# Masked attention with residual and layer norm: attention moved between maxima and scores in every fourth block, and the last row sums taken over by TensorE

## The chip, the cores and the metric

One core of a Trainium2 chip. The time is the device time of one launch in microseconds: 899.4 us as the median of three runs of the kernel before (899.29 to 900.45). The engines are named as in the profile: PE is TensorE (matmuls), PEld its weight loads, DVE is VectorE, ACT is ScalarE, POOL is GpSimd, SP issues the DMAs.

## The reference

Eight graphs of 1024 nodes with 256 features, four heads of 64, a boolean adjacency matrix as mask:

```
q, k, v = split_heads(x @ Wq), split_heads(x @ Wk), split_heads(x @ Wv)
sim  = einsum('bhid,bhjd->bhij', q, k) * 64 ** -0.5
sim  = where(adj[:, None], sim, -finfo.max)
out  = einsum('bhij,bhjd->bhid', softmax(sim), v)
x    = layernorm(x + out.merge_heads() @ Wo + bo)
```

Inputs and output are float32.

## The kernel before

A batch (graph) is worked in two passes, one for each pair of heads (`pp` 0 and 1; `s` counts the passes, 16 in all), and a pass in two halves of 512 queries (`f`). A half has four blocks; so a pass has blocks n = 0 to 7, and a block is 256 keys (two tiles `a` of 128 keys) against the 512 queries, for both heads of the pair (`h`). Scores stand transposed, keys on the partitions, so each softmax maximum has to be known beforehand: it is taken from an untransposed product four blocks ahead and added to the scores as one more matmul (`sel`, `mrow`).

The steps of a block, each engine working its part of them in the one order that `phase_order` writes down:

- `max` (n, a): PE multiplies queries by keys (L408, two matmuls), DVE adds the mask and reduces to a maximum (L573). After the fourth of the `max` units of the last block in a half DVE folds the maxima (L582).
- `s` (n, a): PE makes the scores of a tile, six matmuls on high and low parts (L373) and two that add the maximum (L379); DVE adds the mask (L556); ACT takes the exponential into `probs`, a ring of four blocks (L728). The exponentials of block n count up `p_ready`.
- `att` n-1: PE multiplies the probabilities of the block before by the values into `ot_ps` (L391, four matmuls). It waits for `p_ready` of that block.
- `mt`: PE turns the folded maxima of the next half (L415), DVE puts them into `mrow` (L588).
- POOL adds the probabilities of a half's four blocks up into `psums` (L877 for the half's first block, twice L882 for each other one); `l` is PE's product of `psums` with ones (L442), the row sums, from which ACT and POOL make the reciprocal `rsum` and DVE the normalised `ot` (L600).
- Among these stand projections of later passes (`prj`, L425), values (`v`, L434), output products (`o`, L450), statistics and scaling of the batch before.

In the blocks n = 3 and n = 7, the last of a half, all four `max` units of two matmuls come first, then both `s`, then `att`; in the other blocks it is `max`, `s`, `s`, `max`, `att`. There are 32 such last blocks, one of which (the very last) has no `max` left.

The matmul outputs other than `ot_ps` go round six PSUM banks (`BankRing`): `max` and `s` take two each, `prj`, `mt`, `v`, `o` and `l` one. `take` lets PE wait until the bank's last reader is through. In a last block the first `s` takes a bank of the `max` before and the bank of the `prj` or `v` that closed the block before; the second `s` takes the two banks of the block's own first `max`.

The end of the program (L518 on, and the other engines' last lines): the row sums of the last half are not waited for in one piece. POOL adds block 4 (L877) and block 5 (twice L882) into `psums`, DVE adds block 6 (twice L564) onto it, and PE adds `psums` and the two tiles of block 7 in PSUM, by queries in two quarters of 256 columns (L528, L530, L536). After that come `ot` and the last three output products (L450 x24), residual, statistics and stores. The output of the first half's first tiles (L450 x8) and one half of the last `att` stand ahead of the sums.

Of the kernel before, what the change touches and what calls it, by code (L numbers as in the profile page):

```python
# [9 lines left out]
ALU = mybir.AluOpType  # L10
# [4 lines left out]
HALF = 512  # L15
# [11 lines left out]
def phase_order(pp, first=False, last=False):  # L27

    extra = {
        0: {0: [("prj", (0, 2))], 1: [("o", 0)], 2: [("v", 3)], 3: [("prj", (1, 2))], 4: [("o", 1)], 5: [("o", 2)],
            6: [("prj", (2, 2)), ("conv", 0)], 7: [("prj", (3, 2))]},
        1: {0: [("prj", (0, 2)), ("dev", 0)], 1: [("o", 3)], 2: [("prj", (1, 2)), ("conv", 1)], 3: [("prj", (2, 2)), ("scale", 0)],
            4: [("prj", (3, 2)), ("scale", 2), ("dev", 1)], 5: [("v", 0), ("conv", 2)], 6: [("v", 1), ("scale", 4)],
            7: [("v", 2), ("scale", 6), ("conv", 3)]},
    }[pp]
    after = {0: {0: [("norm", 0)], 4: [("norm", 1)], 5: [("st", 0)], 6: [("st", 1)], 7: [("agg", 0)]},
             1: {0: [("norm", 0)], 1: [("st", 2)], 2: [("st", 3)], 4: [("norm", 1), ("agg", 1)]}}[pp]  # L40
    if first:

        extra = {0: [("v", 1), ("conv", 3)], 1: [("v", 2)], 2: [("v", 3)], 3: [("prj", (0, 2))], 4: [("prj", (1, 2))],
                 6: [("prj", (2, 2)), ("conv", 0)], 7: [("prj", (3, 2))]}
        after = {}
    if last:

        extra = {0: {1: [("o", 0)], 2: [("v", 3)], 4: [("o", 1)], 5: [("o", 2)], 6: [("o", 3)], 7: [("dev", 0)]},
                 1: {2: [("dev", 1), ("scale", 0)], 3: [("scale", 2)], 4: [("scale", 4)], 5: [("scale", 6)]}}[pp]
        after = {0: {0: [("norm", 0)], 4: [("norm", 1)], 5: [("st", 0)], 6: [("st", 1), ("agg", 0)], 7: [("st", 2)]},  # L50
                 1: {0: [("norm", 0)], 1: [("st", 3), ("agg", 1)], 4: [("norm", 1)]}}[pp]
    blocks = []
    for n in range(8):
        order = [("mt", 0)] if first and n == 0 else []
        if n % 4 == 3:
            order += [("max", (n, 0)), ("max", (n, 1)), ("s", (n, 0)), ("s", (n, 1))]
        else:
            order += [("max", (n, 0)), ("s", (n, 0)), ("s", (n, 1)), ("max", (n, 1))]
        order += [("att", n - 1)] if n else [("att_before", 7)]
        if n % 4 == 3:  # L60
            order.append(("mt", n // 4 + 1))
        order += after.get(n, [])
        if n % 4 == 1:
            order.append(("l", 0 if n > 4 else 1))
        blocks.append(order + extra.get(n, []))
    return blocks
# [51 lines left out]
def masked_attention_residual_norm(nc, xt, x, adj, adjt, wq, wk, wv, wo, bo, out):  # L118
    B, N, D = x.shape
    H = 4  # L120
    DH = D // H
    PAIRS = H // 2
    T = N // P
    KT = D // P
    SCALE = DH ** -0.5
    RING = 4
# [10 lines left out]
    with ExitStack() as ctx:  # L137
# [66 lines left out]
        def n_unit(s, n, a, h):  # L204
            return s * 32 + (4 * n + 2 * a + h + 1)
# [7 lines left out]
        def n_half(s, f):  # L213
            return s * 2 + (f + 1)

        def n_sum(s, n):
            return s * 14 + (n // 4) * 7 + (n % 4) * 2 + 1
# [135 lines left out]
        def _(pe):  # L353
            ring = BankRing(all_banks)

            def take(kind, idx, b, pp):
                banks = []
                for bank, before in ring.take(kind, idx, b, pp):
                    if before is not None:
                        pe.wait_ge(*bank_free(*before))  # L360
                    banks.append(bank)
                return banks
# [152 lines left out]
            drive(body)  # L515

            end = 2 * B - 1  # L518
            pe.wait_ge(S["n_done"], n_half(end, 0))
            bank, = take("o", 0, B, 0)  # L520
            output(0, bank)
            banks = [take("l", 1, B, 0)[0], take("l", 1, B, 0)[0]]
            attend_tile(end, T - 1, 0)
            pe.wait_ge(S["sum_done"], n_sum(end, T - 2))
            for c in range(2):
                qs = slice(c * HALF // 2, (c + 1) * HALF // 2)
                for h in range(2):
                    nc.tensor.matmul(banks[c][h * DH:(h + 1) * DH, 0:HALF // 2], ones[:], psums[:, h, 1, qs], start=True, stop=False)  # L528
                for h in range(2):
                    nc.tensor.matmul(banks[c][h * DH:(h + 1) * DH, 0:HALF // 2], ones[:], probs[(T - 1) % RING][:, h, 0, qs],  # L530
                                     start=False, stop=False)
            pe.wait_ge(S["p_ready"], n_unit(end, T - 1, 1, 1))
            for c in range(2):
                qs = slice(c * HALF // 2, (c + 1) * HALF // 2)
                for h in range(2):
                    last = nc.tensor.matmul(banks[c][h * DH:(h + 1) * DH, 0:HALF // 2], ones[:], probs[(T - 1) % RING][:, h, 1, qs],  # L536
                                            start=False, stop=True)
                last.then_inc(S["l_full"], 1)
            attend_tile(end, T - 1, 1).then_inc(S["pv_done"], 1)
# [7 lines left out]
        def _(dve):  # L547
            ring = BankRing(all_banks)

            def mask(s, n, a, banks):  # L550
# [3 lines left out]
                for h in range(2):  # L554
                    dve.wait_ge(S["st_full"], n_unit(s, n, a, h))
                    nc.vector.scalar_tensor_tensor(out=banks[h][:], in0=mask_t[:, j, f * HALF:(f + 1) * HALF], scalar=-1.0, in1=banks[h][:],  # L556
                                                   op0=ALU.add, op1=ALU.add).then_inc(S["masked"], 1)

            def sum_block(n):

                for a in range(2):
                    dve.wait_ge(S["p_ready"], n_unit(2 * B - 1, n, a, 1))
                    dve.wait_ge(S["sum_done"], n_sum(2 * B - 1, n - 1) + a)
                    nc.vector.tensor_tensor(out=psums[:, :, 1], in0=psums[:, :, 1], in1=probs[n % RING][:, :, a],  # L564
                                            op=ALU.add).then_inc(S["sum_done"], 1)

            def maxima(s, i, a, banks):
                if a == 0:
# [69 lines left out]
            def body(b, par, first, last):  # L638
                for pp in range(2):
                    s = b * 2 + pp  # L640
                    for kind, idx in steps_of(b, pp):
                        if not present(kind, idx, pp, first, last):
                            ring.skip(kind)
                            continue
                        banks = [bank for bank, _ in ring.take(kind, idx, b, pp)] if kind in BANKS_OF else []
                        if kind == "s":
                            if last and pp == 1 and idx == (7, 0):
                                normalise(s, 0)
                            mask(s, *idx, banks)
                            if last and pp == 1 and idx == (7, 1):  # L650
                                sum_block(6)
                        elif kind == "max":
                            maxima(*max_of(s, idx[0]), idx[1], banks)
                        elif kind == "mt":
                            rows(s, idx, banks[0])
                        elif kind == "norm":
                            normalise(s - 1, idx)
                        elif kind == "o":
                            residual(b - 1, idx, banks[0])
                        elif kind == "st":  # L660
                            statistics(b - 1, idx)
                        elif kind == "agg":
                            aggregate(b - 1, slice(idx * T // 2, (idx + 1) * T // 2))
# [173 lines left out]
        def _(pool):  # L837
# [73 lines left out]
            def body(b, par, first, last):  # L911
                for pp in range(2):
                    s = b * 2 + pp
                    for n, block in enumerate(blocks_of(b, pp)):
                        if (pp, n) == (1, 0 if last else 2) and not first:
                            deviation(b - 1, 0)
                        if (pp, n) == (1, 3 if last else 5) and not first:
                            deviation(b - 1, 1)
                        if not (last and pp == 1 and n > 5):
                            sum_block(s, n)  # L920
                        for kind, idx in block:
                            if kind == "prj" and present(kind, idx, pp, first, last):
                                low_part(s + idx[1], idx[0])
                        if n == 0 and s > 0:
                            exact_reciprocal(s - 1, 1)
                        if n == 4:
                            exact_reciprocal(s, 0)
                        if (pp, n) == (0, 3) and not first:
                            add_bias(b - 1, 1)
                        if (pp, n) == (1, 7):  # L930
                            add_bias(b, 0)
                if last:
                    add_bias(b, 1)
# [35 lines left out]
```

## Time and profile before

| | |
|---|---|
| median of three runs | 899.4 us |
| profiled execution, its own time | 899.79 us |
| its span from first to last instruction | 897.4 us |
| PE busy | 859.7 us (96%) |
| POOL, DVE, ACT busy | 774.3, 751.9, 533.2 us (86%, 84%, 59%) |
| granted TensorE clock over the span | 0.993 |

### The profile page before, as it was taken

The page shows a single profiled execution, that of the slowest core. Times are in us where ns is not written, and L with a number is a line of the kernel's source. Part 1 is how long each engine was busy: PE and PEld are TensorE (multiplying, and loading weights), DVE is VectorE, ACT ScalarE, POOL GpSimd, SP SyncE. Part 2 cuts the span into 40 slices and gives each one's busy share as a digit, 9 for nine tenths or more (in the row PEclk, how much of TensorE's full clock was granted, in tenths as well). Part 3 has the DMA queues.
Part 4 walks back from the last instruction along what each step waited for, and adds up shares of the span by engine and source line. Part 5 has one row for each costly group of instructions (what it writes and reads, how often), then busy time and mean ns, then how long its engine had stood idle before and what let it go on. Part 6 is the DMA issues. An engine that isn't in the chain of part 4 may idle for free.

```text
span 897.4 us, 15613 instructions
## 1 busy us (share of the span) xinstructions
PE 859.7 (96%) x5414; PEld 433.4 (48%) x5414; DVE 751.9 (84%) x1846; ACT 533.2 (59%) x895; POOL 774.3 (86%) x512
## 2 busy tenths in 40 slices
PE   8999999999999999999999999999999999999865
PEld 3544455445454445444455445445455445554432
DVE  5788878988888978888888988888878988899955
ACT  5656664557645676466764667555774557644542
POOL 3569998889998899988998989988989889998891
PEclk9999999999999999999999999999999999999997
DMA  6101030001500024000330003300042001200021
GB/s 194 60 24 37 12 118 24 13 2 42 158 25 12 2 71 129 25 12 1 107 95 24 13 1 124 101 1 12 25 134 66 12 1 57 86 1 1 24 71 47
DMA packets 40540, 44.11 MB, mean 49 GB/s; under 512 B 1936, under 2 KB 36368, under 8 KB 40464
## 3 DMA queue, kind: packets, MB, share of 16 engines
q1 hardware_dynamic: 39920, 42.87, 15.0%
q8 instruction: 44, 0.72, 0.3%
q10 hardware_dynamic: 544, 0.26, 0.1%
q14 instruction: 32, 0.26, 0.1%
HBM read 34.73 MB, written 8.39 MB: 48 GB/s over the span
## 4 chain that ended last, share of the span: by engine, by line
PE 88%; DVE 4%; POOL 3%; ACT 2%; issue 2%; POOLq 0%; DVEq 0%; ACTq 0%
PE ot_ps L391 24%; PE ps L373 20%; PE ps L425 12%; PE ps L408 9%; PE ps L434 6%; PE ps L379 6%; PE ps L450 5%; PE ps L442 3%; POOL psums L882 2%; DVE ps L573 2%; DVE ps L556 1%; DVE psums L564 1%; PE ps L415 1%; ACT probs L728 0%; PE ps L490 0%
## 5 line engine op out<-in xcount | busy, mean ns | idle before, releaser
L882 POOL TENSOR_TENSOR psums<-psums,probs 128x1024 f32<-128x1024 f32 x188 | 446.9, 2377 | 24.6 <-ACT probs L728 5.6
L728 ACT ACTIVATE probs<-ps 128x512 f32<-128x512 f32 x512 | 292.7, 597 | 222.6 <-DVE ps L556 222.1
L573 DVE CUSTOM_DVE_ANT_0 ps<-ps,mask_n 128x512 f32<-128x512 f32 x512 | 342.2, 717 | 90.9 <-PE ps L408 82.8
L556 DVE SCALAR_TENSOR_TENSOR ps<-mask_t,ps 128x512 f32<-128x512 uint8 x512 | 321.1, 696 | 7.3 <-PE ps L379 7.1
L391 PE MATMUL ot_ps<-probs,v_sb 128*64 128x512 f32 x1024 | 248.1, 605 | 0.0
L373 PE MATMUL ps<-staged 64*128 64x512 f32 x1536 | 231.6, 403 | 14.2 <-DVE mx L573 8.8
L373 PEld LDWEIGHTS ps<-staged 64*128 64x128 f32 x1536 | 145.1, 185 | 67.1 <-DVE mx L573 29.3
L408 PE MATMUL ps<-staged 64*128 64x512 f32 x512 | 115.5, 460 | 3.1 <-ACT staged L739 1.5
L391 PEld LDWEIGHTS ot_ps<-probs,v_sb 128*64 128x64 f32 x1024 | 62.2, 136 | 113.4 <-issue 113.2
L379 PE MATMUL ps<-mrow,sel 64*128 64x512 f32 x512 | 106.0, 393 | 0.0
L408 PEld LDWEIGHTS ps<-staged 64*128 64x128 f32 x512 | 48.4, 184 | 98.3 <-issue 49.6
L868 POOL TENSOR_TENSOR staged<-plain,staged 128x512 fp32r<-128x512 f32 x64 | 82.2, 1284 | 15.5 <-ACT plain L747 15.4
L852 POOL TENSOR_TENSOR sums<-sums,rsum 128x512 f32<-128x512 f32 (+1 forms) x32 | 40.9, 1277 | 55.6 <-ACT rsum L733 55.5
L877 POOL TENSOR_TENSOR psums<-probs 128x1024 f32<-128x1024 f32 x32 | 76.0, 2375 | 4.1 <-ACT probs L728 4.1
L739 ACT ACTIVATE staged<-ps 128x512 fp32r<-128x512 f32 x64 | 38.3, 599 | 67.5 <-PE ps L425 67.5
L573 DVE DVE_READ_ACCUMULATOR2_ANT mx<- 128x1 f32 x512 | 72.9, 142 | 0.0
L434 PE MATMUL ps<-wv,xt_sb 128*64 128x256 f32 x512 | 60.7, 379 | 0.6 <-ACT probs L728 0.6
L719 ACT ACTIVATE mask_n<-adj_u 128x2048 bf16<-128x2048 uint8 x32 | 61.1, 1910 | 0.0
L450 PE MATMUL ps<-wo,ot 128*64 128x256 f32 x512 | 60.5, 379 | 0.0
L425 PE MATMUL ps<-xt_sb,wq 128*64 128x512 f32 x256 | 60.5, 593 | 0.0
L425 PE MATMUL ps<-xt_sb,wk 128*64 128x512 f32 x256 | 60.5, 593 | 0.0
L379 PEld LDWEIGHTS ps<-mrow,sel 64*128 64x128 f32 x512 | 52.2, 184 | 7.2
(68 smaller groups left out, 596.9 us busy)
## 6 DMA issues: line engine op xcount, KB each, us to landing
adj_u<-in_adj_dram SPq DMA_DIRECT2D x32, 256.0 KB, 4.3
mask_t<-in_adjt_dram SPq DMA_DIRECT2D x32, 256.0 KB, 4.2
y<-in_x_dram SPq DMA_DIRECT2D x16, 512.0 KB, 3.8
xt_sb<-in_xt_dram SPq DMA_DIRECT2D x15, 512.0 KB, 3.6
out_dram<-y SPq DMA_DIRECT2D x15, 512.0 KB, 2.9
xt_sb<-in_xt_dram SPq DMA_DIRECT2D x2, 256.0 KB, 3.4
out_dram<-y SPq DMA_DIRECT2D x2, 256.0 KB, 3.0
wv<-in_wv_dram SPq DMA_DIRECT2D x1, 256.0 KB, 6.3
```

The costliest lines, as they stand in the source:

```text
L373: nc.tensor.matmul(banks[h][:], keys[own, js], queries[own, fs], start=keys is hi[r][1] and queries is hi[r][0], stop=False)
L379: nc.tensor.matmul(banks[h][:], sel[own], mrow[own], start=False, stop=True).then_inc(S["st_full"], 1)
L391: last = nc.tensor.matmul(ot_ps[h * DH:(h + 1) * DH, f], v_sb[:, j, c:c + DH], probs[n % RING][:, h, a], start=(j == 0), stop=(j == T - 1))
L408: nc.tensor.matmul(banks[h][:], hi[r][0][own, i * P:(i + 1) * P], hi[r][1][own, a * HALF:(a + 1) * HALF], start=True, stop=True).then_inc( ...
L425: last = nc.tensor.matmul(bank[half], w_sb[which][:, kt, pp * P + half.start:pp * P + half.stop], xt_sb[:, kt, f * HALF:(f + 1) * HALF], s ...
L434: last = nc.tensor.matmul(bank[half, t * D:(t + 1) * D], xt_sb[:, kt, j * P + half.start:j * P + half.stop], w_sb[2][:, kt, :], start=(kt ...
L450: last = nc.tensor.matmul(bank[half, t * D:(t + 1) * D], ot[:, kt, i * P + half.start:i * P + half.stop], w_sb[3][:, kt, :], start=(kt == ...
L556: nc.vector.scalar_tensor_tensor(out=banks[h][:], in0=mask_t[:, j, f * HALF:(f + 1) * HALF], scalar=-1.0, in1=banks[h][:], op0=ALU.add, op ...
L573: nc.vector.tensor_tensor_reduce(out=banks[h][:], in0=banks[h][:], in1=mask_n[:, i, a * HALF:(a + 1) * HALF], scale=1.0, scalar=-3.0e38, o ...
L728: nc.scalar.activation(probs[n % RING][:, h, a], banks[h][:], ACT.Exp, scale=SCALE * BIG).then_inc(S["p_ready"], 1)
L868: nc.gpsimd.tensor_tensor(out=lo[s % 3][which][:, fs], in0=plain[:, which, fs], in1=hi[s % 3][which][:, fs].bitcast(F32), op=ALU.subtract) ...
L882: nc.gpsimd.tensor_tensor(out=psums[:, :, f], in0=psums[:, :, f], in1=both[:, :, a], op=ALU.add).then_inc(S["sum_done"], 1)
```

## The change

Two edits. In `phase_order` the step `att` n-1 of blocks 3 and 7 is put between the `max` steps and the `s` steps; the `mt` that followed `att` now follows the second `s`. Nothing is added or left out there, and DVE, ACT and POOL meet the same steps in the same order as before. In the last half, whose blocks have no `max`, the step stands in block 7 directly behind the `att` of block 6.

At the end, the sum of block 5 leaves POOL and that of block 6 leaves DVE (`sum_block` of DVE is removed). PE adds these four tiles itself, in sixteen more matmuls of 64x256 with ones; the products with `psums` and with block 7 stay, twelve matmuls, and stand in another order. `add_bias` of POOL for the first half of the last batch comes two blocks earlier.

```diff
-        if n % 4 == 3:
-            order += [("max", (n, 0)), ("max", (n, 1)), ("s", (n, 0)), ("s", (n, 1))]
-        else:
-            order += [("max", (n, 0)), ("s", (n, 0)), ("s", (n, 1)), ("max", (n, 1))]
-        order += [("att", n - 1)] if n else [("att_before", 7)]
-        if n % 4 == 3:
-            order.append(("mt", n // 4 + 1))
+        attention = [("att", n - 1)] if n else [("att_before", 7)]
+        if n % 4 == 3:
+            order += [("max", (n, 0)), ("max", (n, 1))] + attention + [("s", (n, 0)), ("s", (n, 1)), ("mt", n // 4 + 1)]
+        else:
+            order += [("max", (n, 0)), ("s", (n, 0)), ("s", (n, 1)), ("max", (n, 1))] + attention
...
             end = 2 * B - 1
-            pe.wait_ge(S["n_done"], n_half(end, 0))
-            bank, = take("o", 0, B, 0)
-            output(0, bank)
+            first, = take("o", 0, B, 0)
             banks = [take("l", 1, B, 0)[0], take("l", 1, B, 0)[0]]
-            attend_tile(end, T - 1, 0)
-            pe.wait_ge(S["sum_done"], n_sum(end, T - 2))
-            for c in range(2):
-                qs = slice(c * HALF // 2, (c + 1) * HALF // 2)
-                for h in range(2):
-                    nc.tensor.matmul(banks[c][h * DH:(h + 1) * DH, 0:HALF // 2], ones[:], psums[:, h, 1, qs], start=True, stop=False)
-                for h in range(2):
-                    nc.tensor.matmul(banks[c][h * DH:(h + 1) * DH, 0:HALF // 2], ones[:], probs[(T - 1) % RING][:, h, 0, qs],
-                                     start=False, stop=False)
+            parts = [probs[n % RING][:, :, a] for n in (5, 6, 7) for a in range(2)]
+            for n, part in enumerate(parts[:5] + [psums[:, :, 1]]):
+                if n == 4:
+                    pe.wait_ge(S["n_done"], n_half(end, 0))
+                    output(0, first)
+                    attend_tile(end, T - 1, 0)
+                if n == 5:
+                    pe.wait_ge(S["sum_done"], n_sum(end, 4))
+                for c in range(2):
+                    for h in range(2):
+                        nc.tensor.matmul(banks[c][h * DH:(h + 1) * DH, 0:HALF // 2], ones[:], part[:, h, c * HALF // 2:(c + 1) * HALF // 2],
+                                         start=n == 0, stop=False)
...
-                            if last and pp == 1 and idx == (7, 1):
-                                sum_block(6)
...
-                        if not (last and pp == 1 and n > 5):
+                        if not (last and pp == 1 and n > 4):
                             sum_block(s, n)
...
-                        if (pp, n) == (1, 7):
+                        if (pp, n) == (1, 5 if last else 7):
                             add_bias(b, 0)
```

PE's order before, from the projection that closes block 6 of a first pass to the projection that closes block 7 (L408 is `max`, L373 and L379 are `s`, L391 is `att`, L415 is `mt`, L425 is `prj`):

```order
L425 MATMUL ps<-xt_sb,wk 64x512 x4
L408 MATMUL ps<-staged 128x512 x4
L373 MATMUL ps<-staged 128x512 x6
L379 MATMUL ps<-mrow,sel 128x512 x2
L373 MATMUL ps<-staged 128x512 x6
L379 MATMUL ps<-mrow,sel 128x512 x2
L391 MATMUL ot_ps<-probs,v_sb 64x512 x4
L415 MATMUL ps<-ident,m 64x128 x2
L425 MATMUL ps<-xt_sb,wq 64x512 x4
```

The same stretch of PE now (line numbers are two lower):

```order
L423 MATMUL ps<-xt_sb,wk 64x512 x4
L406 MATMUL ps<-staged 128x512 x4
L389 MATMUL ot_ps<-probs,v_sb 64x512 x4
L371 MATMUL ps<-staged 128x512 x6
L377 MATMUL ps<-mrow,sel 128x512 x2
L371 MATMUL ps<-staged 128x512 x6
L377 MATMUL ps<-mrow,sel 128x512 x2
L413 MATMUL ps<-ident,m 64x128 x2
L423 MATMUL ps<-xt_sb,wq 64x512 x4
```

The four attention matmuls went up past both scores; the maxima's transposition follows the scores at once.

PE's order at the end before, from the `att` of block 5 on:

```order
L391 MATMUL ot_ps<-probs,v_sb 64x512 x4
L373 MATMUL ps<-staged 128x512 x6
L379 MATMUL ps<-mrow,sel 128x512 x2
L373 MATMUL ps<-staged 128x512 x6
L379 MATMUL ps<-mrow,sel 128x512 x2
L391 MATMUL ot_ps<-probs,v_sb 64x512 x4
L450 MATMUL ps<-wo,ot 64x256 x8
L391 MATMUL ot_ps<-probs,v_sb 64x512 x2
L528 MATMUL ps<-psums,ones 64x256 x2
L530 MATMUL ps<-probs,ones 64x256 x2
```

And now, from the two `att` steps that stand together:

```order
L389 MATMUL ot_ps<-probs,v_sb 64x512 x8
L371 MATMUL ps<-staged 128x512 x6
L377 MATMUL ps<-mrow,sel 128x512 x2
L371 MATMUL ps<-staged 128x512 x6
L377 MATMUL ps<-mrow,sel 128x512 x2
L530 MATMUL ps<-probs,ones 64x256 x16
L448 MATMUL ps<-wo,ot 64x256 x8
L389 MATMUL ot_ps<-probs,v_sb 64x512 x2
L530 MATMUL ps<-probs,ones 64x256 x4
L530 MATMUL ps<-psums,ones 64x256 x4
L536 MATMUL ps<-probs,ones 64x256 x4
```

The `att` of block 6 moved ahead of the last scores, and sixteen products with ones came in behind them, ahead of the first output product.

## Rows read from the trace of the kernel before

**Rows 1.** Chain of waits by line, from 45 to 750 us, then from 800 us on.

```profile
by line: PE ot_ps L391 28.0%; PE ps L373 23.5%; PE ps L425 13.4%; PE ps L408 10.5%; PE ps L379 7.0%; PE ps L450 5.9%; PE ps L434 5.9%; PE ps L442 3.2%; issue 1.0%; PE ps L415 0.8%; DVE ps L573 0.6%; DVE mx L573 0.3%
...
by line: POOL psums L882 18.9%; DVE ps L573 8.5%; DVE ps L556 6.7%; DVE psums L564 6.5%; PE ot_ps L391 5.6%; issue 5.0%; PE ps L450 3.5%; POOL rsum L857 3.3%; POOL sums L852 3.3%; PE ps L442 2.8%; POOL sums L854 2.7%; DVE stats L612 2.1%; A
```

**Rows 2.** One batch by windows: stretch, us, busy us of each engine, clock, DMA.

```profile
206.60:314.20 107.60, 106.08 (x677) 53.48 (x674) 92.47 (x229) 66.74 (x113) 98.06 (x65) 1.00 0.16 50
```

**Rows 3.** Waits of PE: who for whom, us in total, times, longest.

```profile
PE ps L373 <- DVE mx L573: 8.8, 15, 0.6
PE ps L528 <- DVE psums L564: 6.9, 1, 6.9
```

**Rows 4.** PE's timeline around a block 7: start, us, what, count, idle before.

```profile
281.77 0.73 PE L408 MATMUL ps<-staged 64*128 64x512 f32 x4
...
286.94 0.39 PE L415 MATMUL ps<-ident,m 128*64 128x128 f32 x4
...
289.32 0.86 PE L373 MATMUL ps<-staged 64*128 64x512 f32 x6
...
291.32 0.45 PE L408 MATMUL ps<-staged 64*128 64x512 f32 x2
291.70 0.65 PE L391 MATMUL ot_ps<-probs,v_sb 128*64 128x512 f32 x2
```

**Rows 5.** PE's timeline around the block 3 before it.

```profile
254.87 0.73 PE L408 MATMUL ps<-staged 64*128 64x512 f32 x4
...
259.85 0.39 PE L415 MATMUL ps<-ident,m 128*64 128x128 f32 x4
```

**Rows 6.** DVE's timeline in the block 7 of rows 4.

```profile
285.21 2.48 DVE L556 SCALAR_TENSOR_TENSOR ps<-mask_t,ps 128x512 f32<-128x512 uint8 x4
...
289.63 0.70 DVE L573 CUSTOM_DVE_ANT_0 ps<-ps,mask_n 128x512 f32<-128x512 f32 x1 [1.06 <-PE ps L408]
```

**Rows 7.** ACT's timeline in the same block.

```profile
286.01 2.31 ACT L728 ACTIVATE probs<-ps 128x512 f32<-128x512 f32 x4 [1.24 <-DVE ps L556]
```

**Rows 8.** PE's timeline at the end.

```profile
858.16 1.08 PE L442 MATMUL ps<-psums,ones 128*64 128x512 f32 x4 [2.44 <-POOL psums L882]
...
859.97 0.40 PE L379 MATMUL ps<-mrow,sel 64*128 64x512 f32 x2
860.20 0.87 PE L373 MATMUL ps<-staged 64*128 64x512 f32 x6
...
861.24 1.94 PE L391 MATMUL ot_ps<-probs,v_sb 128*64 128x512 f32 x8
863.11 0.97 PE L373 MATMUL ps<-staged 64*128 64x512 f32 x6
...
866.94 1.90 PE L450 MATMUL ps<-wo,ot 128*64 128x256 f32 x16
868.67 1.03 PE L391 MATMUL ot_ps<-probs,v_sb 128*64 128x512 f32 x4
876.59 1.12 PE L528 MATMUL ps<-psums,ones 128*64 128x256 f32 x4 [6.89 <-DVE psums L564]
...
882.50 5.55 PE L450 MATMUL ps<-wo,ot 128*64 128x256 f32 x48
```

**Rows 9.** DVE's timeline at the end.

```profile
860.40 2.49 DVE L556 SCALAR_TENSOR_TENSOR ps<-mask_t,ps 128x512 f32<-128x512 uint8 x4 [4.97 <-PE ps L379]
...
865.79 2.48 DVE L556 SCALAR_TENSOR_TENSOR ps<-mask_t,ps 128x512 f32<-128x512 uint8 x4
869.98 6.55 DVE L564 TENSOR_TENSOR psums<-psums,probs 128x1024 f32<-128x1024 f32 x2 [1.71 <-POOL psums L882]
```

**Rows 10.** ACT's timeline at the end: the exponentials of block 6.

```profile
862.09 2.04 ACT L728 ACTIVATE probs<-ps 128x512 f32<-128x512 f32 x4
```

**Rows 11.** Windows at the end: the clock stands third from the right.

```profile
858.00:868.60 10.60, 10.44 (x68) 5.38 (x70) 5.58 (x9) 6.79 (x13) 9.37 (x7) 1.00 0.31 101
...
876.60:881.60 5.00, 5.00 (x24) 2.87 (x26) 1.72 (x4) 0.00 (x0) 0.00 (x0) 0.51 0.00 0
```

More of the change, by code:

```diff
@@ L535, in _ @@
                 for h in range(2):
-                    last = nc.tensor.matmul(banks[c][h * DH:(h + 1) * DH, 0:HALF // 2], ones[:], probs[(T - 1) % RING][:, h, 1, qs],
+                    last = nc.tensor.matmul(banks[c][h * DH:(h + 1) * DH, 0:HALF // 2], ones[:], parts[5][:, h, qs],
                                             start=False, stop=True)
@@ L557, in mask @@
                                                    op0=ALU.add, op1=ALU.add).then_inc(S["masked"], 1)
[L559 to L565, printed above, removed]
             def maxima(s, i, a, banks):
```

## Prediction

> **What bounds the kernel now.** I read the chain of waits first, split at the last batch. Up to 750 us PE holds nearly all of it, line after line, with 1.0% of issue and 0.9% of DVE [rows 1]. From 800 us on it is another kernel: POOL's sums, DVE's maxima and masks, and DVE's own sum L564 lead, and PE has little [rows 1]. So an edit counts in the body by what it takes from PE's stream, and at the end by what it takes from the sums.
>
> The windows say how near the others are: in a batch of 107.60 us PE is busy 106.08, POOL 98.06 and DVE 92.47, at clock 1.00 [rows 2]. PE's waits then name the two places that the change touches: scores that wait for something after the maxima, 15 times and 8.8 us, at most 0.6 each, and one wait of 6.9 us for DVE's sum at the end [rows 3]. The 8.8 us are not the whole, because a matmul's end is modelled; I go by distances between starts.
>
> **Edit 1, attention between maxima and scores.** Nothing is added or removed; what can go is the time in which the first scores wait for their banks. From the first of the four maxima to the transposition behind attention it is 286.94 - 281.77 = 5.17 us in the block 7 shown [rows 4], and 259.85 - 254.87 = 4.98 in the block 3 [rows 5]. In batches 0 to 6 there are two places a batch like the one (the block before closes with a projection) and two like the other (it closes with values), 14 of each.
>
> The new order without waits, from pieces that the trace has:
> - four maxima: one pair at 0.23 (two matmuls of that shape, 860.20 - 859.97) [rows 8], the other with the border to attention at 0.38 (291.70 - 291.32) [rows 4]: 0.61;
> - attention with the border to scores: 863.11 - 861.24 = 1.87 [rows 8];
> - first scores, four pairs at 0.23: 0.92;
> - second scores with the border to a matmul of 128 rows: 861.24 - 860.20 = 1.04 [rows 8].
>
> Together 4.44, so 0.73 less in the first kind and 0.54 in the second.
>
> These pieces hold the price of two more borders between products that use the array by 64 rows (maxima, scores) and those that use it by 64 columns (attention): a pair takes 0.38 instead of 0.23 when attention follows. The Trainium skill (TensorEngine Tiling (Array Packing), section Key Properties) speaks against the change here: changing the tiling mode, not just the tile, makes TensorE drain. It gives no time for it; the row's 0.15 agrees that there is one. If it cost nothing, each place would win 0.15 more; what a far larger one would do is the third rival.
>
> What is late next? The scores now come behind attention. The first masked score is to be had at 281.77 + 0.61 + 1.87 + 0.69 + 0.43 = 285.37, where 0.69 is three pairs and 0.43 the way from the last pair's start to DVE (859.97 to 860.40) [rows 8, 9]. DVE wants it at 285.21 [rows 6], so masks and exponentials slip by 0.16. The four exponentials then end at 286.01 + 2.31 + 0.16 = 288.48 [rows 7], and the next block's first scores, which need the banks of these, stand at 289.32 - 0.73 = 288.59 [rows 4]: 0.11 to spare, about what a release takes. DVE waits 1.06 us for PE soon after [rows 6], so its slip is not handed on. Attention's own wait, for the block before, is covered: in this block those exponentials are issued a block earlier. With so little to spare I take 0.07 off each place (between nothing, if the release fits, and 0.73, if the exponentials rule): 14 x 0.66 + 14 x 0.47 = 15.8 us.
>
> In the last batch three more places have maxima, but there the chain goes by DVE and POOL [rows 1]. Earlier attention buys nothing, and a slip of up to 0.16 may be handed on: I take 0.2 off. Body: 15.6, with bounds 0 and 17.8 (14 x 0.73 + 14 x 0.54). POOL would be busy 98.06 of some 105.3 us a batch, 93%; it has no wait that PE's gain of 2.3 us a batch would use up in full.
>
> **Edit 2, the end.** POOL's sum of block 5 and DVE's of block 6 go. DVE's two additions run 869.98 + 6.55 = 876.53, and PE starts its row sums at 876.59, having stood still since 869.7 [rows 8, 9]. Step by step now:
> - Attention of block 6 stands ahead of the last scores. The exponentials of block 6 end at 862.09 + 2.04 = 864.13 [rows 10], so its second tile runs 864.2 to 865.15 (half of 1.87), and the last scores start there instead of at 863.11 [rows 8]. That is the one new wait, 2.0 us for PE; but DVE masked them only at 865.79 [rows 9], and now at 865.15 + 0.69 + 0.43 = 866.27, 0.48 later.
> - The exponentials start 0.80 behind the masks (285.21 to 286.01) [rows 6, 7], at 867.07; two are done by 868.2 (half of 2.31). The banks for the row sums are those of these two scores, so PE, through with its scores at 867.1, starts the ones at 868.3.
> - Sixteen products with ones. Eight output products of the same 64x256 take 868.67 - 866.94 = 1.73 [rows 8]; sixteen take 3.46, to 871.76. Then the output product 1.73, attention of block 7's first tile 0.94, twelve more ones 2.60, its second tile 0.94: 877.97. The sums of block 4 on POOL and all of block 7's exponentials are long there.
> - The last output products start at 877.97 instead of 882.50 [rows 8]. From there on (reciprocal, products, residual, statistics, stores) the chain is as before: 4.5 us gained.
>
> The clock decides whether these prices hold. In the kernel before the granted clock is 1.00 from 858.00 to 868.60 although PE stood 2.44 us waiting just before 858.16, and 0.51 in the stretch behind the idle 6.89 us [rows 8, 11]. In the new end PE waits some 2.4, 1 and 1.2 us, never near 6.89, so I take full speed. The Trainium skill (TensorE: Matmul & The Clock Gate, Part 1) says that an idle TensorE is set to 1.2 GHz and needs sustained work to come back; the 0.51 agrees, and what it would do at the end is the second rival. Bounds of the end: 5.1 lost (all of it at half clock) and 5.7 gained (no wait for block 7's exponentials).
>
> **Sum.** The profiled execution took 899.79; 899.79 - 15.6 - 4.5 = 879.7. It lies 0.4 above the median of 899.4, so 879.3 for a median.
>
> **Rivals.**
> - The next wait takes over in the body. The spare 0.11 us at the next block's scores rests on modelled latencies; were the exponentials 0.7 later than worked out, each place would win nothing. For it: 0.11 is thin, and PE's stream is tied to DVE and ACT at that point in every half. Against it: DVE's 1.06 us behind the place. Time 899.4 - 4.5 = 894.9; with half of the gain 887.
> - The end runs at half clock. From 868.3 to 877.97 PE has 9.7 us of work; at 1.2 GHz that is 19.3, to 887.6, 5.1 later than before. For it: the 0.51 already seen there. Against it: the three waits are short. Time 899.4 - 15.6 + 5.1 = 888.9.
> - Slower: the two added borders cost far more than 0.15 each, since after a wait on semaphores the array has to be emptied and refilled. Priced at PE's longest stop ahead of scores, 0.6 [rows 3], once at each border, that is 1.2 us at 31 places: 899.4 + 37.2 - 15.8 - 4.5 = 916.3. It decides from about 0.9 us a place, when attention to scores would take 2.7 instead of 1.87. Against it: the 1.87 already has such a border, and waits, in it.
>
> **Chances.** Forecast 0.75, first rival 0.12, second 0.08, third 0.04, and 0.01 that gains and losses cancel. Its own range is 876 to 884 (a place wins between 0.40 and its full amount, the end 4 to 5.7). For 8 in 10 I let the upper end reach to the second rival and the lower to the sum of both upper bounds, 899.4 - 17.8 - 5.7 = 875.9: 875 to 890. A change under 0.2% (1.8 us) could not be told from none in a measurement of this kernel. The forecast and the first two rivals are all faster by more: 0.94; the same 0.02; slower 0.04.
>
> **What would show it.** Right: PE's waits of L371 (L373 before) for maxima nearly gone; a batch of some 105.3 us instead of 107.6; 4.4 to 4.6 us from the first of four maxima to the transposition; scores starting about 1.9 behind attention; ones that start close behind the last exponentials and end near 4.5 us earlier, with clock 1.00. Wrong: a new wait of the scores of block 4 or 0 for `probs`, the same period of a batch, or a clock near 0.5 while PE adds the ones.

## The result, and the profile after

The changed kernel takes 884.53 us (median of four runs, 884.30 to 885.05) where the kernel before took 899.86 beside it (899.29 to 900.45): a ratio of 0.983, 95% interval 0.9813 to 0.9847. Forecast were 879.3 us, so 15.3 us were gained of 20.1. The profiled execution took 884.30 us with a span of 882.6; before it was 899.79 and 897.4.

The chain of waits by line, from 45 to 740 us, shows that PE still holds it:

```profile
by line: PE ot_ps L389 28.4%; PE ps L371 23.2%; PE ps L423 13.4%; PE ps L406 10.9%; PE ps L377 7.1%; PE ps L432 6.0%; PE ps L448 6.0%; PE ps L440 3.2%; PE ps L413 1.4%; ACT probs L718 0.3%; DVE ps L556 0.1%; issue 0.1%; ACTq L717 0.0%; DVEq
```

Against [rows 1], the maxima's line of DVE (L573 there, L565 now) has left the chain, and issue fell from 1.0% to 0.1%. What is left is PE's own stream. One batch by windows, the columns as in [rows 2]:

```profile
206.60:312.40 105.80, 105.80 (x674) 52.66 (x672) 92.75 (x231) 66.30 (x113) 97.96 (x65) 1.00 0.16 51
```

This batch takes 105.8 us instead of 107.6 (from a transposition to the same one a batch later 309.05 - 203.22 = 105.83 now, 313.98 - 206.43 = 107.55 before), and PE has no idle time left in it. Forecast were 105.3. In the mean of five batches it is 105.9. The waits of PE, answering to [rows 3]:

```profile
PE ps L371 <- ACT probs L718: 4.0, 7, 1.4
PE ps L440 <- POOL psums L872: 2.2, 1, 2.2
PE ps L530 <- ACT probs L718: 1.2, 1, 1.2
```

The 15 waits of scores for maxima (8.8 us) and the one of 6.9 for DVE's sum are gone. Scores now wait for exponentials 7 times, 4.0 us in all, where it was 6 times and 2.4 us, and the ones wait 1.2. One of the seven is new and stands in the body, in the block behind a place (a place is a block 3 or 7); the other six are in the last batch:

```profile
364.56 0.96 PE L371 MATMUL ps<-staged 64*128 64x512 f32 x6 [0.23 <-ACT probs L718]
```

Now the place itself. PE's timeline (start, us, what, count, idle before) around the block 7 of [rows 4], and below at the end:

```profile
277.97 0.73 PE L406 MATMUL ps<-staged 64*128 64x512 f32 x4
278.63 1.94 PE L389 MATMUL ot_ps<-probs,v_sb 128*64 128x512 f32 x8
280.50 0.96 PE L371 MATMUL ps<-staged 64*128 64x512 f32 x6
281.30 0.40 PE L377 MATMUL ps<-mrow,sel 64*128 64x512 f32 x2
281.53 0.85 PE L371 MATMUL ps<-staged 64*128 64x512 f32 x6
282.22 0.40 PE L377 MATMUL ps<-mrow,sel 64*128 64x512 f32 x2
282.55 0.44 PE L413 MATMUL ps<-ident,m 128*64 128x128 f32 x4
282.82 1.89 PE L423 MATMUL ps<-xt_sb,wq 128*64 128x512 f32 x8
...
834.22 0.44 PE L413 MATMUL ps<-ident,m 128*64 128x128 f32 x4
836.02 0.97 PE L371 MATMUL ps<-staged 64*128 64x512 f32 x6 [1.36 <-ACT probs L718]
...
846.65 1.28 PE L440 MATMUL ps<-psums,ones 128*64 128x512 f32 x4 [2.18 <-POOL psums L872]
847.86 1.65 PE L371 MATMUL ps<-staged 64*128 64x512 f32 x6
849.31 0.63 PE L377 MATMUL ps<-mrow,sel 64*128 64x512 f32 x2
...
851.25 3.65 PE L389 MATMUL ot_ps<-probs,v_sb 128*64 128x512 f32 x16
854.84 0.97 PE L371 MATMUL ps<-staged 64*128 64x512 f32 x6
...
858.15 3.67 PE L530 MATMUL ps<-probs,ones 128*64 128x256 f32 x32 [1.17 <-ACT probs L718]
861.62 1.93 PE L448 MATMUL ps<-wo,ot 128*64 128x256 f32 x16
...
867.66 5.57 PE L448 MATMUL ps<-wo,ot 128*64 128x256 f32 x48
```

From the first of the four maxima to the transposition are 282.55 - 277.97 = 4.58 us, where it was 5.17 [rows 4] and 4.98 [rows 5]; forecast were 4.44. No row there has a wait. Below the first gap stand the last batch's last transposition and the end, answering to [rows 8]. Before, that transposition stood here:

```profile
846.21 0.39 PE L415 MATMUL ps<-ident,m 128*64 128x128 f32 x4
```

At the end the row sums L440 start 858.16 - 846.65 = 11.51 us earlier than before, and the last output products 882.50 - 867.66 = 14.84 earlier. So the body gave 11.5 (forecast 15.6) and the end 14.84 - 11.51 = 3.33 (forecast 4.5).

The rows from 847.86 on are slow: six products for scores last 1.65 us where six take 0.97 at 854.84. The windows with the granted clock, third from the right, tell why:

```profile
846.60:851.20 4.60, 4.55 (x20) 2.69 (x20) 1.23 (x2) 2.95 (x6) 3.46 (x2) 0.63 0.02 4
857.00:871.50 14.50, 13.35 (x114) 9.79 (x116) 5.99 (x10) 3.40 (x7) 4.43 (x4) 1.00 0.03 9
```

Behind the wait of 2.18 us for POOL the clock is 0.63 of full over 4.6 us, much of it at the lower level of 1.2 GHz. Behind the 2.44 before it was 1.00 [rows 11]. While PE adds the ones it is 1.00.

DVE's timeline in the block 7 above, answering to [rows 6]:

```profile
281.73 2.49 DVE L556 SCALAR_TENSOR_TENSOR ps<-mask_t,ps 128x512 f32<-128x512 uint8 x4 [0.24 <-PE ps L377]
...
285.28 0.70 DVE L565 CUSTOM_DVE_ANT_0 ps<-ps,mask_n 128x512 f32<-128x512 f32 x1 [0.19 <-PE ps L406]
```

DVE now waits for the first masked score, and its wait for the next maxima shrank from 1.06 to 0.19.

### The profile page after: what moved, and what is told of

Same layout as the page of the kernel before. It is cut to its first block, busy times and chain, and to the rows that moved or that the text cites. A ratio compares the mean times of both kernels' runs of the same rounds, so it can differ in the third digit from the quotient of the medians.

```text
span 882.6 us, 15668 instructions
## 1 busy us (share of the span) xinstructions
PE 860.4 (97%) x5446; PEld 433.0 (49%) x5446; DVE 748.3 (85%) x1844; ACT 530.8 (60%) x895; POOL 767.9 (87%) x510
## 4 chain that ended last, share of the span: by engine, by line
PE 91%; DVE 4%; ACT 2%; POOL 2%; issue 1%; DVEq 0%; POOLq 0%; ACTq 0%
PE ot_ps L389 25%; PE ps L371 20%; PE ps L423 12%; PE ps L406 10%; PE ps L432 6%; PE ps L377 6%; PE ps L448 5%; PE ps L440 3%; DVE ps L556 1%; DVE ps L565 1%; ACT probs L718 1%; PE ps L413 1%; POOL psums L872 1%; PE ps L530 1%; PE ps L488 0%
## 5 line engine op out<-in xcount | busy, mean ns | idle before, releaser
L872 POOL TENSOR_TENSOR psums<-psums,probs 128x1024 f32<-128x1024 f32 x186 | 442.1, 2377 | 24.9 <-ACT probs L718 6.0
L565 DVE CUSTOM_DVE_ANT_0 ps<-ps,mask_n 128x512 f32<-128x512 f32 x512 | 342.1, 716 | 68.6 <-PE ps L406 60.5
L371 PEld LDWEIGHTS ps<-staged 64*128 64x128 f32 x1536 | 142.9, 186 | 65.9 <-DVE mx L565 31.9
L406 PEld LDWEIGHTS ps<-staged 64*128 64x128 f32 x512 | 48.4, 184 | 98.7 <-issue 47.7
L858 POOL TENSOR_TENSOR staged<-plain,staged 128x512 fp32r<-128x512 f32 x64 | 82.2, 1284 | 15.5 <-ACT plain L737 15.4
L565 DVE DVE_READ_ACCUMULATOR2_ANT mx<- 128x1 f32 x512 | 72.6, 142 | 0.0
```

Source lines behind the costliest of these rows:

```text
L371: nc.tensor.matmul(banks[h][:], keys[own, js], queries[own, fs], start=keys is hi[r][1] and queries is hi[r][0], stop=False)
L406: nc.tensor.matmul(banks[h][:], hi[r][0][own, i * P:(i + 1) * P], hi[r][1][own, a * HALF:(a + 1) * HALF], start=True, stop=True).then_inc( ...
L565: nc.vector.tensor_tensor_reduce(out=banks[h][:], in0=banks[h][:], in1=mask_n[:, i, a * HALF:(a + 1) * HALF], scale=1.0, scalar=-3.0e38, o ...
L858: nc.gpsimd.tensor_tensor(out=lo[s % 3][which][:, fs], in0=plain[:, which, fs], in1=hi[s % 3][which][:, fs].bitcast(F32), op=ALU.subtract) ...
L872: nc.gpsimd.tensor_tensor(out=psums[:, :, f], in0=psums[:, :, f], in1=both[:, :, a], op=ALU.add).then_inc(S["sum_done"], 1)
```

## The experiments

Each ratio is to the kernel before, run beside it. The diffs are against the changed kernel and cut at `...`.

**The first edit alone** (the new `phase_order`, the end as it was):

```diff
-            parts = [probs[n % RING][:, :, a] for n in (5, 6, 7) for a in range(2)]
+            pe.wait_ge(S["sum_done"], n_sum(end, T - 2))
...
+                            if last and pp == 1 and idx == (7, 1):
+                                sum_block(6)
```

> Attention moved as in the changed kernel, the end as before. Theory (places after the maxima lose 0.4 us each, 28 of them): the body is 11.5 us earlier at the first half's row sums of the last pass, and the old end, bound by DVE's sum of block 6, carries it through: 888 to 889. Rival (the two edits need each other): over 891. Rival (the body has little to do with it): 899.

Measured: 888.15 us, ratio 0.9866 (0.9852 to 0.9881), as expected: 12.5 us between the medians are the first edit's. Counted from the first transposition, its trace gives 11.5 up to the row sums. Its PE timeline at the end:

```profile
847.90 1.08 PE L440 MATMUL ps<-psums,ones 128*64 128x512 f32 x4 [2.18 <-POOL psums L880]
...
850.98 4.00 PE L389 MATMUL ot_ps<-probs,v_sb 128*64 128x512 f32 x16
...
866.36 1.12 PE L526 MATMUL ps<-psums,ones 128*64 128x256 f32 x4 [6.58 <-DVE psums L562]
```

The old wait for DVE is there again, 6.58. And the same wait of 2.18 for POOL did not lower the clock: from the row sums to attention are 3.08 us, where the changed kernel took 851.25 - 846.65 = 4.60.

**The second edit alone** (old order, new end):

```diff
-        attention = [("att", n - 1)] if n else [("att_before", 7)]
...
+            order += [("max", (n, 0)), ("max", (n, 1)), ("s", (n, 0)), ("s", (n, 1))]
...
+        order += [("att", n - 1)] if n else [("att_before", 7)]
```

> The old order of attention, the new end. Theory: the body keeps its period of 107.6 us, and the last scores stand ahead of the last attention again, so the ones need not wait 1.2 us for exponentials: 4.5 + 1.2 = 5.7 earlier at the last output products, 894.2; 895.7 if the clock falls at the wait for POOL as in the changed kernel. Rival (the end is worth only the 3.3 us that the changed kernel shows): 896.5.

Measured: 895.18 us, 0.9944 (0.9928 to 0.9961), toward the time expected with a fallen clock; and in its window the clock did fall:

```profile
858.60:863.20 4.60, 4.60 (x20) 2.26 (x20) 0.77 (x2) 2.56 (x5) 2.80 (x2) 0.63 0.02 4
```

The edits measured apart are worth 12.5 and, by the ratio, 0.0056 x 900 = 5.0; together they gave 15.3, some 2 us less than both. Here the ones followed without a wait (`probs` were ready), and putting the last scores back (below) puts a price of 1.2 us on that; the rest can't be told from the clock and the start of the program, which differ between executions (below).

**Attention split round the second maxima**, which adds one pair of borders to every place (a border is a change between products of 64 rows and products of 64 columns):

```diff
-            order += [("max", (n, 0)), ("max", (n, 1))] + attention + [("s", (n, 0)), ("s", (n, 1)), ("mt", n // 4 + 1)]
+            order += [("max", (n, 0)), ("att0", n - 1), ("max", (n, 1)), ("att1", n - 1), ("s", (n, 0)), ("s", (n, 1)), ("mt", n // 4 + 1)]
```

> The changed kernel with the attention of blocks 3 and 7 split: first maxima, first tile, second maxima, second tile, scores. Same matmuls, two more borders between 64-row and 128-row products at 31 places, no new wait. Theory (a border costs 0.11 to 0.15 us, which is what the forecast missed behind attention): 0.25 to 0.3 a place at the 28 that PE paces, 7 to 8.5 us slower than the changed kernel, 891.5 to 893. Rival (the 0.80 us of the first scores is a wait for a bank or a weight, a border is free): 884.5.

Measured: 894.94 us, 0.994 (0.9925 to 0.9955), 10.4 more than the changed kernel; 9.8 of it lie between the second and the thirtieth of the 32 transpositions, which is 28 places (795.44 - 48.95 = 746.49 us there, 784.89 - 48.18 = 736.71 in the changed kernel). PE's timeline at the place:

```profile
281.57 0.50 PE L406 MATMUL ps<-staged 64*128 64x512 f32 x2
282.00 1.08 PE L389 MATMUL ot_ps<-probs,v_sb 128*64 128x512 f32 x4
283.01 0.51 PE L406 MATMUL ps<-staged 64*128 64x512 f32 x2
283.45 1.08 PE L389 MATMUL ot_ps<-probs,v_sb 128*64 128x512 f32 x4
284.46 0.96 PE L371 MATMUL ps<-staged 64*128 64x512 f32 x6
...
286.51 0.44 PE L413 MATMUL ps<-ident,m 128*64 128x128 f32 x4
```

The place takes 286.51 - 281.57 = 4.94 us instead of 4.58, with the same products and no wait: 0.36 for one added pair of borders (64 rows to 64 columns and back). That it cost nothing is refuted, and it cost more than the 0.25 to 0.3 that I expected. The Trainium skill (TensorEngine Tiling (Array Packing), section Key Properties) says that a change of tiling mode drains TensorE; the 0.36 agrees.

**PE kept busy in the wait for POOL** (four products with ones into a bank that the row sums then overwrite; work is added, none left out):

```diff
+                if (s, f) == (2 * B - 1, 0):
+                    for h in (0, 1, 0, 1):
+                        nc.tensor.matmul(bank[h * DH:(h + 1) * DH, :], ones[:], probs[0][:, h, 0], start=True, stop=True)
```

> The changed kernel with four more matmuls (64x512 with ones, into the bank that the row sums then overwrite) in PE's wait for POOL in the last half. Theory (the clock fell there because PE stood still for 2.2 us, and cost 1.5 us): clock 1.00 through the scores of block 6, row sums to attention in 3.1 instead of 4.6 us, 883.0 to 883.4 in all. Rival (the fall has another cause, or DVE and POOL set that stretch): 884.5.

Measured: 883.43 us, 0.9812 (0.9797 to 0.9827), as expected. PE's timeline, then the window:

```profile
846.98 1.08 PE L443 MATMUL ps<-psums,ones 128*64 128x512 f32 x4 [0.42 <-POOL psums L875]
...
850.06 4.01 PE L389 MATMUL ot_ps<-probs,v_sb 128*64 128x512 f32 x16
```

```profile
846.90:850.00 3.10, 3.02 (x20) 1.65 (x20) 0.77 (x2) 1.83 (x4) 2.36 (x2) 1.00 0.00 0
```

The clock stayed at 1.00 and the stretch to attention took 3.08 us. One run with a busy wait doesn't show that the wait was the cause, since the clock may also hold behind an idle one (first edit alone).

**The last block's scores ahead of attention again**:

```diff
-        if n % 4 == 3:
+        if last and pp == 1 and n == 7:
+            order += [("max", (n, 0)), ("max", (n, 1)), ("s", (n, 0)), ("s", (n, 1))] + attention + [("mt", 2)]
+        elif n % 4 == 3:
```

> The changed kernel, but in the last block of all the scores stand ahead of the attention again. Theory (the attention of block 6 in front of the last scores makes PE wait 1.2 us for their exponentials later): the wait of the ones for probs goes, the ones start right behind the attention, 1.2 us less, 883.3. Rival (the wait only moves, because the clock's fall or POOL sets the stretch): 884.5.

Measured: 883.92 us, 0.9828 (0.9815 to 0.9842); by time alone it can't be told from the changed kernel. The trace can tell:

```profile
847.03 1.36 PE L442 MATMUL ps<-psums,ones 128*64 128x512 f32 x4 [2.16 <-POOL psums L874]
...
857.33 3.62 PE L532 MATMUL ps<-probs,ones 128*64 128x256 f32 x32
...
866.82 5.54 PE L450 MATMUL ps<-wo,ot 128*64 128x256 f32 x48
```

The ones stand behind attention with no wait, and from the row sums to the last output products are 866.82 - 847.03 = 19.79 us instead of 867.66 - 846.65 = 21.01, with the clock fallen in both (the row sums start 4.6 us ahead of attention in either). So attention ahead of the last scores costs the end 1.2 us.

**The last pass's first row sums one block later**, so that PE does not wait for POOL:

```diff
+            late = [("l", 0)] if last and pp == 1 and n == 6 else []
+            order += [("max", (n, 0)), ("s", (n, 0)), ("s", (n, 1)), ("max", (n, 1))] + attention + late
...
-                            if last and pp == 1 and idx == (7, 0):
+                            if last and pp == 1 and idx == (7, 1):
                                 normalise(s, 0)
```

> The changed kernel with the row sums of the last pass's first half one block later, behind the attention of block 5, and their normalisation on DVE behind the last masks. Theory (PE's 2.2 us wait for POOL and the 1.5 us of half clock are both paid there): no wait, clock 1.00, 3.0 to 3.7 us less, 880.8 to 881.5. Rival (the reciprocal behind these sums then comes too late for the output product): 884 or more.

Measured: 881.75 us, 0.9804 (0.9791 to 0.9818), 2.8 us less than the changed kernel by the medians, 2.3 by the ratios: a little less than the 3.0 to 3.7 expected. Its PE timeline, then the window:

```profile
835.55 0.44 PE L414 MATMUL ps<-ident,m 128*64 128x128 f32 x4
...
865.57 5.58 PE L449 MATMUL ps<-wo,ot 128*64 128x256 f32 x48
```

```profile
846.00:852.00 6.00, 5.73 (x34) 2.96 (x36) 2.49 (x4) 4.22 (x9) 4.18 (x2) 1.00 0.27 91
```

No wait for POOL is left there, the clock is 1.00, and from the last transposition to the last output products are 865.57 - 835.55 = 30.02 us instead of 867.66 - 834.22 = 33.44 (and 36.29 before). That is 3.4 us, as expected; the start of the profiled execution was 1.1 us longer.

**Both of these**, the last two diffs together:

> The two edits of the runs above together. Theory: 4.2 to 4.9 us less than the changed kernel, 879.6 to 880.3. Rival (the one takes the other's gain): 881 to 883.

Measured: 881.46 us, 0.9801 (0.9788 to 0.9815): missed, by over a microsecond. The end, from the last transposition, gave 33.44 us less 865.32 - 835.65 = 29.67, which is 3.8 us, not 4.2 or more, because of a wait that I had not seen coming:

```profile
852.00 0.97 PE L374 MATMUL ps<-staged 64*128 64x512 f32 x6 [0.78 <-ACT sums L754]
```

The last scores need the bank in which the row sums stand, and ACT copies these only behind its exponentials. The rest is a start-up of 1.2 us more in the profiled execution (below).

**Both, and one half of attention behind the scores** (the first tile between maxima and scores, the second behind the scores):

```diff
+            order += [("max", (n, 0)), ("max", (n, 1)), ("att0", n - 1), ("s", (n, 0)), ("s", (n, 1)), ("att1", n - 1), ("mt", n // 4 + 1)]
```

> The run above with only the first tile of the attention between maxima and scores, the second behind the scores with the transposition. As many borders as in the changed kernel, 0.94 us of cover instead of 1.87. Theory (the waits that went were at most 0.95 us a place, and DVE's 0.24 us wait for the first scores is what the other tile costs): no wait returns, the scores are 0.9 earlier, 0 to 1.5 us less than the run above. Rival (the second scores need the whole cover): 0.3 a place slower, 8 us.

Measured: 879.57 us, 0.9782 (0.9769 to 0.9796), the fastest of all here. PE's timeline at the place, then DVE's masks:

```profile
278.63 1.08 PE L392 MATMUL ot_ps<-probs,v_sb 128*64 128x512 f32 x4
...
281.68 1.08 PE L392 MATMUL ot_ps<-probs,v_sb 128*64 128x512 f32 x4
```

```profile
281.40 2.48 DVE L563 SCALAR_TENSOR_TENSOR ps<-mask_t,ps 128x512 f32<-128x512 uint8 x4
```

DVE no longer waits at the masks. The two medians are 1.9 us apart, a little more than the 1.5 that I expected at most. The two profiled executions are 2.7 apart, and of these 1.0 is start-up and 1.6 the body up to the last transposition, though each place is 4.63 instead of 4.58 long. The wait of 0.23 us in the body is gone too. How the rest of the body came to be shorter is not shown. That one tile is too little cover, and the waits for maxima come back (8 us), is refuted: no scores wait for them.

**The changed kernel and the kernel before once more**, one execution each, for the clock:

> The changed kernel once more, one look. Is the fall of the clock at the 2.2 us wait for POOL fixed by the program, or does it differ from execution to execution? Theory (it differs, since the kernel before waited 2.44 us there at full clock and the same program up to there with the new end alone fell): the stretch from row sums to attention reads 3.1 or 4.6 us, and either can come. Rival (the program fixes it): 4.6 again.

> The kernel before once more, one look, for the same question. Theory (it differs): 3.1 or 4.6 us from the row sums at about 858 us to the attention behind the next scores. Rival (the program fixes it): 3.1 again.

Measured: 884.23 and 899.5 us. Both waited for POOL, and neither clock fell:

```profile
847.79 1.08 PE L440 MATMUL ps<-psums,ones 128*64 128x512 f32 x4 [2.18 <-POOL psums L872]
...
850.86 4.01 PE L389 MATMUL ot_ps<-probs,v_sb 128*64 128x512 f32 x16
...
867.60 5.56 PE L448 MATMUL ps<-wo,ot 128*64 128x256 f32 x48
```

```profile
857.96 1.08 PE L442 MATMUL ps<-psums,ones 128*64 128x512 f32 x4 [2.38 <-POOL psums L882]
...
861.03 1.94 PE L391 MATMUL ot_ps<-probs,v_sb 128*64 128x512 f32 x8
```

The changed kernel's stretch to attention took 3.07 us this time, and 4.60 in the first profile: the fall belongs to the execution, not to the change. Of the 1.5 us spared, 0.3 were lost again behind attention (867.60 - 850.86 = 16.74 us to the last output products, 16.41 in the first profile), and the start-up was 1.1 us longer, so the time is the same.

## Why the prediction was right, and where its sizes were off

- **What bounds the kernel**: right. What the first edit took from PE's stream shortened every batch, and no engine took over: POOL is busy 97.96 of 105.80 us and PE has no idle time for it.
- **A place without waits, 4.44 us**: mis-sized, it is 4.58. The maxima with the border to attention take 278.63 - 277.97 = 0.66 (taken: 0.61), attention with its border 1.87 (1.87), and the first six score products 281.30 - 280.50 = 0.80, where I had taken three pairs at 0.23 (the second six, with no border ahead of them, do take 282.22 - 281.53 = 0.69). The first pair behind attention is 0.11 slow, beyond the border that the 1.87 holds. Attention is followed by scores at the old end too, and the row behind the one of [rows 8] had it, 863.92 - 863.11 = 0.81:

```profile
287.16 1.89 PE L425 MATMUL ps<-xt_sb,wq 128*64 128x512 f32 x8
...
863.92 0.39 PE L379 MATMUL ps<-mrow,sel 64*128 64x512 f32 x2
```

  I had not read on to that row. And the projection behind the transposition starts 0.27 later (282.82 - 282.55) where it had been 0.22 (287.16 - 286.94). So a place wins 5.17 - 4.58 - 0.05 = 0.54 and 4.98 - 4.58 - 0.05 = 0.35, and 14 of each 12.5, where the forecast was 15.8; its own deduction of 0.07 was the smaller error. The transpositions show 11.9 over these 28 places (797.15 - 48.59 = 748.56 before, 736.71 now), because the wait at 364.56 came in (next point). That the first edit alone reads 12.5 as well is in part luck: its trace has 11.5 up to the row sums and 0.4 behind them.
- **What is late next**: right, and as thin as it said. DVE's slip was 0.24 instead of 0.16, it was taken up in the 1.06 and 0.19 of it was left; no wait of scores for exponentials sits in this place. The first rival came once in the body, at 364.56: 0.23 us for exponentials in the block behind a place, after which the next transposition stands 388.71 - 361.75 = 26.96 us behind the one before it, where the same step takes 282.55 - 255.97 = 26.58 in the batch ahead. It came in full in the last batch, where DVE leads: behind the last transposition the scores wait 1.36 us for exponentials where it was 0.68, and row sums come 846.65 - 834.22 = 12.43 behind it instead of 858.16 - 846.21 = 11.95. I had taken off 0.2 for this; it was 0.48. Body: 846.21 - 834.22 = 12.0 up to the last transposition, less 0.48.
- **The end, 4.5**: the order of events was right. The ones waited 1.17 us for exponentials (forecast 1.2) and from attention to the last output products went 867.66 - 851.25 = 16.41 us (forecast 877.97 - 861.24 = 16.73). What failed is full speed ahead of it. I had looked for the clock behind the ones, after the waits of 2.4, 1 and 1.2 us, and taken the 2.44 of before with clock 1.00 as a sign that such a wait is harmless. It cost 4.60 - 3.08 = 1.52 us ahead of attention, of which 0.3 came back behind it (16.41 instead of 16.74), so 3.33 were left. The second execution of the changed kernel, where the clock held, bears the other terms out: from row sums to last output products it took 867.60 - 847.79 = 19.81 us where the kernel before took 882.50 - 858.16 = 24.34, which is 4.53 gained of the 4.5 forecast, and 16.74 from attention on. So the clock alone took 1.2 us from the end. The second rival came in small, at another place.
- **The third rival**, dear borders: refuted in its size. A pair of borders costs 0.36, not 1.2, and the place has no wait.
- **Sum**: 11.5 + 3.3 = 14.8 us between the spans (897.4 and 882.6). The two profiled times are 15.5 apart, so 0.7 us lie outside the spans; the medians are 15.3 apart. 884.5 stands just above 876 to 884, the range that the forecast gave for itself, and inside 875 to 890.

What stays open is why a wait of 2.2 to 2.4 us lowers the clock in some executions (the first of the changed kernel, the second edit alone, attention split, the last scores put back) and not in others (before, twice; the first edit alone; the changed kernel again). No run separated that.

## What to carry to other kernels

Price a moved instruction by a row in which it follows the same kind of neighbour, and read one row further than the border itself: the first pair behind a border was slow too, which took 0.11 us from the gain of each of 28 places. Where an order buys nothing for one engine, ask what it costs the next: half of attention was cover enough for the maxima, and the other half only delayed the masks. And a single wait for a slow engine near the end can cost more than its length: with the row sums one block later the end was 3.4 us shorter, where the wait had been 2.18.

## What the runs showed of the hardware

- An order that alternates between products of 64 rows and of 64 columns pays about 0.36 us for each pair of borders (4.94 against 4.58 us, same products, no wait).
- TensorE's clock fell behind a wait of 2.18 us in one execution of a program (0.63 over 4.6 us) and not in another. The Trainium skill (TensorE: Matmul & The Clock Gate, Part 1) has an idle TensorE set to 1.2 GHz; the fall agrees with it in direction, the execution where the clock held at 1.00 behind the same wait does not show it.
- The start of a program differs between executions: the first transposition stood at 25.66 us in the profiles of before and after, at 26.86 with the first edit alone, and at 26.84 and 25.83 in the last two variants. All of it arises in PE's first products: they start at 1.04 in every profile, and the second group of projections starts at 6.54 before, at 6.55 in the changed kernel and at 7.73 with both later edits. The granted clock reads 1.00 from 1 to 9 us in all three, so the rows do not show why. So differences of a microsecond between kernels were read from stretches inside a trace.
